# A graph layer and a mixture of experts on one core: 128-row blocks with a short last one, and work moved between the stages ahead of the block loop

**Trace summary.** How to read it: one execution, slowest core, us unless ns; L and a number is a source line. 1 busy time by engine, 2 the same in 40 slices (tenths; PEclk the granted TensorE clock), 3 DMA queues, 4 the chain that set the end, 5 groups by cost and what they waited for, 6 DMA issues and landing times.

```text
span 733.0 us, 17337 instructions
## 1 busy us (share of the span) xinstructions
PE 638.6 (87%) x5515; PEld 538.7 (73%) x5515; DVE 532.4 (73%) x1795; ACT 327.6 (45%) x821; POOL 432.4 (59%) x447
## 2 busy tenths in 40 slices
PE   2786478787246999999999999999999999999997
PEld 1423367676233888888888888888888888888885
DVE  6899775786264677777777787777777777788553
ACT  0502723345000355555554445555555555444564
POOL 7001055886667777777666666667666766676300
PEclk9867577898755899999999999999999999999999
DMA  8646461111033343333333333333333333333200
GB/s 233 221 131 134 74 101 48 48 35 34 20 79 103 104 112 112 114 110 104 94 104 99 97 101 100 101 103 99 101 101 103 96 97 100 89 108 100 63 9 15
DMA packets 52380, 69.57 MB, mean 95 GB/s; under 512 B 19815, under 2 KB 41020, under 8 KB 52348
## 3 DMA queue, kind: packets, MB, share of 16 engines
q0 software_dynamic: 21952, 50.59, 25.1%
q1 hardware_dynamic: 30396, 18.58, 9.5%
HBM read 61.25 MB, written 7.89 MB: 94 GB/s over the span
## 4 chain that ended last, share of the span: by engine, by line
PE 71%; POOL 8%; DVE 7%; DMA 5%; issue 4%; ACT 4%; SPq 1%; POOLq 0%; ACTq 0%; DVEq 0%
PE py L1271 24%; PE ph L1262 18%; PE pagg L1200 15%; POOL rec_scratch L532 7%; PE pagg L1211 3%; DMA rec_scratch<-cellrow,placeof 3%; DVE posf L700 3%; PE pmisc L1251 2%; ACT xh L999 2%; POOL stage L557 2%; PE pmisc L1107 2%; PE py L1168 1%; DMA stage<-h_scratch,gidx 1%; PE pagg L1219 1%; PE pmisc L1242 1%
## 5 line engine op out<-in xcount | busy, mean ns | idle before, releaser
L557 POOL DMA_INDIRECT stage<-h_scratch,gidx x350 | 341.2, 975 | 145.9 <-issue 99.9
L1078 ACT ACTIVATE wide<-ph,b1T,fac 128x128 f32<-128x128 f32 x400 | 159.0, 455 | 227.3 <-PE ph L1262 216.3
L1271 PE MATMUL py<-w2s,wide 128*128 128x256 f32 x800 | 211.3, 387 | 1.9 <-ACT wide L1078 1.9
L1262 PEld LDWEIGHTS ph<-wide,w1p 128*128 128x128 f16 x2400 | 152.0, 98 | 28.7
L1262 PE MATMUL ph<-wide,w1p 128*128 128x128 f16 x2400 | 167.9, 220 | 0.0
L1200 PE MATMUL pagg<-stage 128*128 128x256 f16 x1050 | 157.0, 283 | 9.1 <-DMA stage<-h_scratch,gidx 7.9
L933 DVE SCALAR_TENSOR_TENSOR wide<-py,sm,wide 128x256 f32<-128x256 f32 x200 | 96.2, 481 | 78.4 <-PE py L1271 77.0
L1271 PEld LDWEIGHTS py<-w2s,wide 128*128 128x128 f32 x800 | 136.2, 190 | 17.0 <-ACT wide L1078 2.6
L1200 PEld LDWEIGHTS pagg<-stage 128*128 128x128 f16 x1050 | 109.6, 115 | 19.8 <-issue 10.6
L532 POOL DMA_INDIRECT rec_scratch<-cellrow,placeof x56 | 75.1, 1342 | 58.7 <-ACT cellrow L1007 43.5
L848 DVE TENSOR_TENSOR stage<-stage,recd 128x512 f16<-128x512 f16 x250 | 98.6, 421 | 2.6
(11 more groups left out here) (241 smaller groups left out, 707.0 us busy)
## 6 DMA issues: line engine op xcount, KB each, us to landing
stage<-h_scratch,gidx POOLq DMA_INDIRECT x350
xpb<-in_L_gnn_b POOLq DMA_DIRECT2D x1, 3200.0 KB, 49.5
xpb<-in_x SPq DMA_DIRECT2D x1, 3125.0 KB
out<-wide SPq DMA_DIRECT2D x25, 125.0 KB
xt<-in_x SPq DMA_DIRECT2D x1, 3072.0 KB
h_scratch<-hs SPq DMA_DIRECT2D x24, 128.0 KB, 1.8
w1s<-in_L_ffn_w SPq DMA_DIRECT2D x1, 2048.0 KB, 13.7
w2s<-in_L_ffn_w SPq DMA_DIRECT2D x1, 2048.0 KB, 15.9
```

What stands on the lines that cost most here:

```text
L557: pool.indirect_dma_start(G[:, c, :, :].rearrange("p s d -> p (s d)"), None, h_dram[:, :], bass.IndirectOffsetOnAxis(ap=gidx[:, q, c:c + 1 ...
L1078: ins = a.activation(hT[:, e % 2, m, :], ph[e % 2][:, m * P:(m + 1) * P], ACT.Gelu, bias=b1T[:, e * KC + m:e * KC + m + 1], scale=fac[:, 3:4])
L1262: ins = t.matmul(ph[e % 2][:, m * P:(m + 1) * P], lhsT=w1p[:, w, e, c, m * P:(m + 1) * P], rhs=x2p[:, q, r, c, :], start=(n == 1), stop=(n ...
L1271: ins = t.matmul(py[e % 2][:, 0:D], lhsT=hT[:, e % 2, m, :], rhs=w2s[:, e * KC + m, :], start=(m == 0), stop=(m == KC - 1))
```

**Starting point.**

- median of 3 runs: 731.53 us (730.07 to 731.76)
- the profiled execution, its own time: 734.78 us
- its span in the profile: 733.0 us
- busy: TensorE, VectorE, GpSimd, ScalarE: 638.6, 532.4, 432.4, 327.6 us
- rank loop: about 30 to 68 us
- sort and table: about 86 to 201 us
- turns: from about 204 us
- TensorE busy from 240 to 680 us: 439.33 of 440 us
- mean granted TensorE clock, 36 to 68 / 114 to 152 / 240 to 680 us: 0.72 / 0.84 / 0.99 of full speed

**Computes.**

```python
def _L0_gnn_ref(x, edge_row, edge_col, edge_val, weight, b):
    h = jnp.matmul(x, weight)
    msgs = edge_val[:, None] * h[edge_col]
    out = jax.ops.segment_sum(msgs, edge_row, num_segments=N_NODES)
    return out + b

def _moe(tokens, router_w, w1, b1, w2, b2):
    logits = tokens.astype(jnp.float32) @ router_w.astype(jnp.float32).T
    probs = jax.nn.softmax(logits, axis=-1)
    rw, re = jax.lax.top_k(probs, TOP_K)
    rw = rw / jnp.maximum(rw.sum(-1, keepdims=True), 1e-12)
    combine = jnp.zeros((N, E), tokens.dtype).at[jnp.arange(N)[:, None], re].set(rw)
    out = tokens
    for e in range(E):
        h = jax.nn.gelu(tokens @ w1[e] + b1[e], approximate=False)
        out = out + combine[:, e:e + 1] * (h @ w2[e] + b2[e])
    return out

x = x + _L0_gnn_ref(_layernorm(x), src, dst, edge_weight, L0_gnn_weight, L0_gnn_b)
x = x + _L0_ffn_ref(_layernorm(x)[None], ...)[0]
```

**Patch.**

- Blocks have 128 rows; the last one has 53, with regions of 2 hot and 6 cold chunks instead of 4 and 14, and its matmuls, activations and additions take 53 tokens.
- `x + gnn_b` was made from a second load of `x` and an accumulating DMA of the bias; now GpSimd adds a broadcast bias to the resident `x`, in 25 additions.
- The largest absolute sum of `w1` joins the two other scale factors; the scaling of `w1` moves ahead of the sort, its rounding behind it. The variance pass no longer waits behind copies that follow the rank loop, and the Newton steps for the row statistics run inside the last steps of the rank loop.
- The sort's operands are interleaved by two edges instead of four.
- `dst` is loaded from ScalarE's queue, `w1` ahead of `x`, and VectorE instead of GpSimd zeroes the tile that clears the records.

```diff
-    BN = N // NB
+    BN = P
+    BL = N - (NB - 1) * BN
-    BG = SW // J
+    JS = 2
+    BG = SW // JS
+    HCL = LAST_HOT_CHUNKS
+    CHL = LAST_CHUNKS
...
-        laneoh = carve(2 * BG * P * J).rearrange("p (a g n j) -> p a g n j", a=2, g=BG, j=J)
+        laneoh = carve(2 * BG * P * JS).rearrange("p (a g n j) -> p a g n j", a=2, g=BG, j=JS)
...
         @block.sync
-            for tile, dram in ((src_i, src), (dst_i, dst), (ew, edge_weight)):
...
+            load_edges(sp, src_i, src, s_src)
+            load_edges(sp, ew, edge_weight, s_ew)
             sp.dma_start(gw[:, :, :], gnn_w.rearrange("(c k) n -> k c n", k=P)).then_inc(s_gw, 16)
+            sp.dma_start(w1s[:, :, :], w1.rearrange("e (c k) n -> k (e c) n", k=P)).then_inc(s_w1, 16)
...
+            sp.dma_start(gb[:, :], gnn_b.rearrange("(a n) -> a n", a=1).to_broadcast([P, D])).then_inc(s_gb, 16)
...
-            sp.dma_start(w1s[:, :, :], w1.rearrange("e (c k) n -> k (e c) n", k=P)).then_inc(s_w1, 16)
-            sp.dma_start(xpb[0:BN, :, :], x.rearrange("(b p) d -> p b d", p=BN)).then_inc(s_xpb, 16)
-            sp.dma_start(xpb[BN:P, :, :], x[0:NB * (P - BN), :].rearrange("(b p) d -> p b d", p=P - BN)).then_inc(s_xpb, 16)
...
         @block.gpsimd
-            pool.memset(zero, 0.0).then_inc(s_zeroed, 1)
...
+            pool.wait_ge(s_x, 48)
+            pool.wait_ge(s_gb, 16)
+            for b in range(NB):
+                nc.gpsimd.tensor_tensor(xpb[:, b, :], xt[:, b, :], gb[:, :], ALU.add).then_inc(s_xpbready, 1)
+
             pool.wait_ge(s_zero, 16)
-            pool.wait_ge(s_xpb, 32)
-            pool.dma_start(xpb[:, :, :], gnn_b.rearrange("(a b n) -> a b n", a=1, b=1).to_broadcast([P, NB, D]),
-                           accum_op=ALU.add).then_inc(s_xpbready, 16)
-
             pool.wait_ge(s_place, 1)
...
             def gather(b, q):
-                for c in range(CH):
+                for c in range(CHL if is_last(b) else CH):
...
         @block.vector
+            v.memset(zero, 0.0).then_inc(s_zeroed, 1)
             dve.wait_ge(s_src, 48)
...
-            dve.wait_ge(s_edges, 96)
+            dve.wait_ge(s_dst, 48)
...
                 elif k == 36:
-                    power_of_two(2, None, pw[:, :], ipw[:, :])
...
+                    v.tensor_scalar(gw[:, :, :], gw[:, :, :], fac[:, 0:1], None, ALU.mult).then_inc(s_gws, 1)
+                elif k >= 37:
+                    norm_step(k - 37)
...
                 def per_edge(tile, width):
-                    return tile.rearrange("p (g j) -> p g j", j=J)[:, :, None, :].to_broadcast([P, BG, width, J])
+                    return tile.rearrange("p (g j) -> p g j", j=JS)[:, :, None, :].to_broadcast([P, BG, width, JS])
...
                 if n == 0:
-                    for k in range(13):
-                        norm_step(k)
-                elif n == 1:
                     places()
...
         @block.scalar
+            act.wait_ge(s_pads, 2)
+            load_edges(act, dst_i, dst, s_dst)
+            act.wait_ge(s_w1, 16)
+            a.activation(wide[:, 0:4, :, :].rearrange("p t a d -> p (t a d)").bitcast(f16), w1s[:, :, :].rearrange("p a n -> p (a n)"), ACT.Abs,
+                         accum_out=amax[:, 2:3]).then_inc(s_w1sum, 1)
             act.wait_ge(s_x, 48)
...
             a.mul(minus_mean[:, :], sumx[:, :], -1.0 / D).then_inc(s_sumx, 1)
-            act.wait_ge(s_setT, 1)
-            a.copy(rwT[:, :, :].rearrange("k c e -> k (c e)"), pagg[1][:, 0:KC * NE]).then_inc(s_setC, 1)
-            a.copy(b1T[:, :], pagg[1][:, 32:32 + NE * KC]).then_inc(s_setC, 1)
...
+            act.wait_ge(s_w1fac, 1)
+            a.mul(w1s[:, :, :], w1s[:, :, :], fac[:, 1:2]).then_inc(s_scaled, 1)
             act.wait_ge(s_xnorm, 1)
             norm(0, 0)
+            act.wait_ge(s_setT, 1)
+            a.copy(rwT[:, :, :].rearrange("k c e -> k (c e)"), pagg[1][:, 0:KC * NE]).then_inc(s_setC, 1)
+            a.copy(b1T[:, :], pagg[1][:, 32:32 + NE * KC]).then_inc(s_setC, 1)
...
-                if n == 9:
-                    act.wait_ge(s_w1fac, 1)
-                    a.mul(w1s[:, :, :], w1s[:, :, :], fac[:, 1:2]).then_inc(s_scaled, 1)
-                elif n == 10:
-                    act.wait_ge(s_scaled, 1)
-                    act.wait_ge(s_where, 1)
-                    a.copy(w1p[:, 0, :, :, :].rearrange("p e c n -> p (e c) n"), w1s[:, :, :]).then_inc(s_hi, 1)
             cells_out(NS - 1, (NS - 1) % 2)
+            act.wait_ge(s_scaled, 1)
+            act.wait_ge(s_where, 1)
+            a.copy(w1p[:, 0, :, :, :].rearrange("p e c n -> p (e c) n"), w1s[:, :, :]).then_inc(s_hi, 1)
...
         @block.tensor
-                    ins = t.matmul(pagg[q][:, 0:FD * HI], lhsT=laneoh[:, q, c // J, :, c % J],
-                                   rhs=moving[:, q, :, c // J, :, c % J], start=(c == 0), stop=(c == SW - 1))
+                    ins = t.matmul(pagg[q][:, 0:FD * HI], lhsT=laneoh[:, q, c // JS, :, c % JS],
+                                   rhs=moving[:, q, :, c // JS, :, c % JS], start=(c == 0), stop=(c == SW - 1))
...
-            def aggregate(b, q, chunks):
-
+            def aggregate(b, q, e):
+
+                ch = CHL if is_last(b) else CH
+                chunks = range(ch * e // NE, ch * (e + 1) // NE)
...
-                            ins = t.matmul(ph[e % 2][:, m * P:(m + 1) * P], lhsT=w1p[:, w, e, c, m * P:(m + 1) * P],
-                                           rhs=x2p[:, q, r, c, :], start=(n == 1), stop=(n == KC * len(PARTS)))
+                            ins = t.matmul(ph[e % 2][:, m * P:m * P + tokens(b)], lhsT=w1p[:, w, e, c, m * P:(m + 1) * P],
+                                           rhs=x2p[:, q, r, c, 0:tokens(b)], start=(n == 1), stop=(n == KC * len(PARTS)))
```

More of the change, by code:

```diff
@@ L8 @@
 CHUNKS = 14
+LAST_HOT_CHUNKS = 2
+LAST_CHUNKS = 6
 SPAN = 28
@@ L80, in build_gnn_moe @@
         iota4 = sb("iota4", [P, P, J], f16)
+        iota2 = sb("iota2", [P, P, JS], f16)
         upto_here = sb("upto_here", [P, P], f16)
@@ L136, in build_gnn_moe @@
         gw = sb("gw", [P, KC, D])
+        gb = sb("gb", [P, D])
         rw_n = sb("rw_n", [NE, D])
@@ L142, in build_gnn_moe @@
         w2s = sb("w2s", [P, NE * KC, D])
[L143 to L151, removed]
+        amax = sb("amax", [P, 3])
+        amaxT = sb("amaxT", [3, 1])
+        amaxd = sb("amaxd", [3, 3])
+        pw = sb("pw", [P, 3])
+        ipw = sb("ipw", [P, 3])
         fac = sb("fac", [P, 5])
@@ L187, in build_gnn_moe @@
         at[0] = 0
-        laneoh = carve(2 * BG * P * J).rearrange("p (a g n j) -> p a g n j", a=2, g=BG, j=J)
-        hioh = carve(2 * BG * HI * J).rearrange("p (a g n j) -> p a g n j", a=2, g=BG, j=J)
-        moving = carve(2 * FD * BG * HI * J).rearrange("p (a f g n j) -> p a f g n j", a=2, f=FD, g=BG, j=J)
+        laneoh = carve(2 * BG * P * JS).rearrange("p (a g n j) -> p a g n j", a=2, g=BG, j=JS)
+        hioh = carve(2 * BG * HI * JS).rearrange("p (a g n j) -> p a g n j", a=2, g=BG, j=JS)
+        moving = carve(2 * FD * BG * HI * JS).rearrange("p (a f g n j) -> p a f g n j", a=2, f=FD, g=BG, j=JS)
         at[0] = 0
@@ L225, in build_gnn_moe @@
         s_src = sem("s_src")
-        s_edges = sem("s_edges")
+        s_dst = sem("s_dst")
+        s_ew = sem("s_ew")
         s_onehot = sem("s_onehot")
@@ L229, in build_gnn_moe @@
         s_gw = sem("s_gw")
-        s_xpb = sem("s_xpb")
+        s_gb = sem("s_gb")
         s_w = sem("s_w")
@@ L362, in turns @@
             turn(1, 1, True, True, False)
-            pairs(eng, lambda b, q: turn(b, q, True, True, True), first=2, steady=4)
+            pairs(eng, lambda b, q: turn(b, q, True, True, True), first=2, last=NB - 2, steady=4)
+            for b in range(NB - 2, NB):
+                turn(b, b % 2, True, True, True)
             turn(NB, NB % 2, False, True, True)
@@ L385, in __call__, with load_edges @@
                 self.eng.wait_ge(self.done, self.base + self.n)
-        @block.sync
-        def _(sp):
+        def load_edges(eng, tile, dram, loaded):
             full = (NS - 1) * P * SW
@@ L393, in _, with is_last, tokens, summed_chunks @@
             rest = E - full - rows * SW
-            sp.wait_ge(s_pads, 3)
-            for tile, dram in ((src_i, src), (dst_i, dst), (ew, edge_weight)):
[L396 to L401, removed]
+            by_span = tile[:, :].rearrange("p (s c) -> p s c", c=SW)
+            eng.dma_start(by_span[:, 0:NS - 1, :], dram[0:full].rearrange("(s p c) -> p s c", p=P, c=SW)).then_inc(loaded, 16)
+            eng.dma_start(by_span[0:rows, NS - 1, :], dram[full:full + rows * SW].rearrange("(p c) -> p c", c=SW)).then_inc(loaded, 16)
+            eng.dma_start(by_span[rows:rows + 1, NS - 1, 0:rest], dram[full + rows * SW:E].rearrange("(p c) -> p c", p=1))\
+               .then_inc(loaded, 16)
+        def is_last(b):
+            return isinstance(b, int) and b == NB - 1
+        def tokens(b):
+            return BL if is_last(b) else BN
+        def summed_chunks(b):
```

(108 more changed lines are left out.)

40 lines of the change are left out of this document (7 added, 33 removed).

**After the run.** New time over old: 0.9868, so faster.

| | before | changed |
|---|---|---|
| median | 730.8 us (729.96 to 731.76) | 721.45 us (720.11 to 722.58) |
| ratio | | 0.9868, 95% interval 0.9842 to 0.9894 |
| profiled execution, its span | 734.78, 733.0 us | 720.11, 718.3 us |

The change gains 9.4 us, a third of the 28 us forecast, and ends just above the range. The two profiled executions lie 14.7 us apart, since the one of before is 4 us over its median and the one after 1.3 us under.

A forecast was written before the change was run, and what follows sets the result against it. Two stages bound the kernel: gapless TensorE turns from about 240 us, nearly unchanged, and the stages before. Records loading 24 us earlier and a last block 4 us shorter gave 731.5 - 24 - 4 = 703 us, range 691 to 719.

The forecast's parts named there:

- The additions "fit into idle time": Bias additions on GpSimd, in the rank loop: they fit into GpSimd's idle time there, with no cost booked.
- The 15 us wait for the accumulating DMA: Before the sort's scatters: they wait 15.0 us at 97.75 us behind their queue's bias DMA, and that wait goes.
- The start of the sort: After the rank loop: VectorE takes over with slot arithmetic, about 3 us, and first batch, 5.1 us; first cells about 84 us.
- The pace of the sort: Sort: GpSimd paces it, 75.1 us busy plus 15.2 us issue for 56 scatters, 90 us in all, ending near 174 us.
- The variance pass: Between rank loop and sort: moved into the loop, its 16 us leave the path; VectorE takes over, gain about 8 us.
- The last block: Short last block, at the end: drops eight chunks, at most 0.41 us each, and some narrow matmuls; 4 us gained.
- Interleaving by two: Sort's operands: taken as neutral, with GpSimd pacing the sort.
- the way to a slower kernel that was named: Sort: interleaving by two halves VectorE's 16-bit product rate, spans take 10.2 instead of 5.1 us, about 757 us; slower 0.07.

**Why the gain was a third of what was forecast.**

**The outcome.** The change gains 9.4 us (ratio 0.9868) and not 28, mainly for two reasons. The additions on GpSimd, which were booked at nothing, cost 5.4 us: without them, and so without the bias, the kernel took 716.1 us (ratio 0.9791). And the wait for the bias DMA, booked at 15 us and meant to give the most, was worth about 3 us where a run measured it. The largest gain that a run isolates is that of the pass that sums the variance: with that pass and the Newton steps that follow it put back behind the rank loop the kernel took 726.6 us, 0.9954 of before, so it is worth 5 to 6 us. In the traces this gain and the additions all but cancel. The first scatter starts only 2.0 us earlier (90.6 instead of 92.6 us), and most of what is gained ahead of the turns lies inside the sort: from its first scatter's start to its last one's it takes 95.1 us instead of 105.5 (103.8 in a second profile of the kernel before). The short last block gives 3.8 us more by the traces (its sums to the end take 47.5 us instead of 51.3).

**The additions "fit into idle time": wrong, a cost put at nothing.** GpSimd was idle during the rank loop, but VectorE was not. During the 17 us of additions VectorE's operations with two operands in SBUF, and some small copies and products from SBUF, took about 0.7 us where they had taken 0.15 to 0.25 us, and the rank loop grew from 40.1 to 47.5 us. Without the additions it took 41.7 us; with a DMA in their place, 42.0 us. "SBUF — State Buffer" of the Trainium skill, section "SBUF: two separate sides", describes a pair of ports that GpSimd and VectorE share as an exclusive lock, held for a whole instruction. The trace agrees: these short operations of VectorE stretch to about one GpSimd addition, 0.69 us: 0.69 us for 3 x 3 elements and 0.79 us for 50 x 50.

**The 15 us wait for the accumulating DMA: the term most mis-sized.** The forecast took the 15.0 us in the chain of waits for a standstill of the scatters, and the standstill for loss. They are the time that the fourth scatter took to land; meanwhile GpSimd issued four more. Its own timeline of the kernel before:

```profile
92.62 1.62 POOL L532 DMA_INDIRECT rec_scratch<-cellrow,placeof  x1 [27.34 <-ACT cellrow L1007]
...
97.75 1.63 POOL L532 DMA_INDIRECT rec_scratch<-cellrow,placeof  x1 [0.31 <-issue]
100.42 1.10 POOL L532 DMA_INDIRECT rec_scratch<-cellrow,placeof  x1 [1.04 <-ACT cellrow L1007]
...
113.59 0.96 POOL L532 DMA_INDIRECT rec_scratch<-cellrow,placeof  x1 [8.26 <-ACT cellrow L1007]
...
120.34 1.31 POOL L532 DMA_INDIRECT rec_scratch<-cellrow,placeof  x1 [1.98 <-ACT cellrow L1007]
...
126.11 4.53 POOL L532 DMA_INDIRECT rec_scratch<-cellrow,placeof  x1 [0.30 <-issue]
130.94 4.97 POOL L532 DMA_INDIRECT rec_scratch<-cellrow,placeof  x1 [0.30 <-issue]
```

GpSimd stood still for 1.0, 8.3 and 2.0 us, 11.3 us in all. With the DMA put back into the changed kernel so that it landed late again (22.7 us after the first scatter, before 19.0 us), GpSimd stood still for 8.0 us, and VectorE took up the first records 2.8 us later than with it landing early, 3.5 us counted from the first scatter: during the wait VectorE stood still at times, and scatters took about 1 us. Without the wait VectorE makes its batches without a gap, and the first three scatters beside them take 3.7 to 5.0 us each. So the thirteenth scatter started 27.8 us after the first in the changed kernel, and 27.7 us in the kernel before: up to there one wait took the other's place.

That is not the whole account. In the kernel before the first four scatters took 1.2 to 1.6 us although VectorE was busy with batches and table rows, without a gap, from 88.7 to 101.0 us, and two of about 5 us came later, as the 17th and 18th; why a scatter beside a batch takes 1.2 us at one time and 5.0 at another stays open. What the wait was worth in the kernel before, no run shows by itself. An estimate from its trace is about 7 us: 11.3 us of standstill, less the 4.2 us by which its scatters were busy for less time (75.1 us against 79.3).

The DMA was late for a reason of its own: the second load of `x` came in 125-row blocks, at 117 GB/s. With 128-row blocks it came earlier, no scatter waited, and the kernel took 717.9 us: by the medians, keeping the DMA would have been 3.6 us better than the additions, though the intervals of the two ratios (0.9805 to 0.9855 and 0.9842 to 0.9894) just overlap.

**The start of the sort: a misreading.** The forecast let VectorE's next work begin at 68.4 us, where ScalarE's variance pass begins. VectorE's own timeline of the kernel before shows the loop going on to 70.4 us:

```profile
69.79 0.59 DVE L700 COPY_PREDICATED posf<-stage,pagg 128x392 f32<-128x392 int16 x1
```

Those 2.0 us, and the 7.4 us by which the loop grew, less 2.7 us by which it started earlier, are 6.7 us, and account for the 6.6 us by which the first scatter came later than forecast (90.6 instead of 84 us).

**The pace of the sort: right engine, low figure.** GpSimd does pace it: after the first, every scatter of the changed kernel follows its forerunner by 0.3 us. But 79.3 us busy and 16.8 us of issue make 96 us, not 90. With GpSimd's waits gone the mean of a scatter rose from 1342 to 1416 ns. With VectorE still a scatter takes 0.96 us; the rest, 79.3 - 56 x 0.96 = 25.5 us, is put down to VectorE's products beside it, which is argued from the timelines.

**Right.** The variance pass: 8 us forecast, 5 to 6 measured. The last block: 4 us forecast, 3.8 by the traces. Interleaving by two: neutral; by four again the kernel took 720.7 us (ratio 0.9851), though the sort's matmuls went from 233 back to 296 ns. VectorE's products run at the same rate either way (2016 and 2018 ns), so the way to a slower kernel that was named didn't come about.

**What stays open.** Scaling and rounding `w1` on ScalarE, in the midst of the sort, delayed the scatters by 2.2 to 4.2 us in the two traces of the kernel before and doesn't in the changed one; this wasn't run by itself. The turns up to the last block are 1.5 us longer after the change, for which no run shows a cause. The shares sum to more than 9.4 us; the profiled executions, 13 to 15 us apart, fit them better than the medians do.

**What to carry to other kernels.**

An engine with idle time isn't free if it shares a way to memory with the engine that paces the stage: ask what runs on that one meanwhile, and how long it will be held up per instruction. A DMA in the chain shows how long it took to land, not how long the engine that issued it stood still, which its own timeline shows. A wait is worth what the next limit leaves of it; before booking it, look at what the other engines do during the wait and what they will collide with once it is gone. Read the end of a loop from the engine that paces it, not from where the chain of waits leaves it.

**What the runs showed of the hardware.**

An indirect scatter on GpSimd takes 0.96 us with VectorE still, and up to 4.97 us while VectorE runs f16 products from SBUF back to back. VectorE's timeline of the changed kernel around the scatter that starts at 94.65 us and ends at 99.51 us:

```profile
93.65 0.41 DVE L789 TENSOR_TENSOR hs<-ptr,hs 128x256 f16<-128x256 f32 x1
93.98 0.61 DVE L777 TENSOR_TENSOR stage<-iota,hif 128x896 f16<-128x896 f16 x1
94.52 2.02 DVE L779 TENSOR_TENSOR stage<-iota,lanef 128x3584 f16<-128x3584 f16 x1
96.45 2.22 DVE L783 TENSOR_TENSOR stage<-stage,fields 128x896 f16<-128x896 f16 x4
98.60 0.74 DVE L789 TENSOR_TENSOR hs<-py,hs 128x256 f16<-128x256 f32 x2
```

It started inside a batch and ended only after that batch, beside operations that read one operand from PSUM (L789). Later scatters beside such batches took 1.3 to 2.6 us, and in the kernel before the first four took 1.2 to 1.6 us; what decides between them stays open.
